# A recommendation tower on one core: pair products packed into five slots instead of six

### Which function is being tuned?

```
e = jnp.stack([tbl_0[ids[:, 0]], ..., tbl_25[ids[:, 25]]], axis=1)
T = jnp.concatenate([dense[:, None, :], embs], axis=1)
Z = jnp.einsum('bnd,bmd->bnm', T, T)
iu0, iu1 = jnp.triu_indices(N, k=1)
z = Z[:, iu0, iu1]
h = jnp.concatenate([z, r_dense], axis=1)
h = jnp.maximum(h @ W_top1 + b_top1, 0.0)      # 479 -> 512
h = jnp.maximum(h @ W_top2 + b_top2, 0.0)      # 512 -> 256
y = h @ W_top3                                 # 256 -> 1
```

### Which lines change?

Pairs gets five slots in place of six. The order of columns in vecs is turned round: the sixteen gathered vectors come first, then the dense vector, then the ten looked-up ones; the five spare columns hold the first five gathered vectors again. Those come from the turned part 0, so evacuate makes two copies there on VectorE, a 128x320 one (line 170) and then the old one (line 171), which alone signals. The memset of spare columns on VectorE, the zeroing of pairs on ScalarE and ScalarE's second copies of columns 0 and 1 are gone.

spread copies seven pieces. Four cover a band each, 32 partitions and five slots, and so every place of pairs. Three more, of 12, 23 and 5 partitions, overwrite parts of bands whose products stand elsewhere; each waits until its band is written (under_dve, under_act). Each piece is two copies an engine.

```diff
-LOW = 3
-SLOTS = (V - LOW) // 4
-DENSE = NH
-COPIES = 2
+DENSE = NG
+FOUND = NG + 1
+COPIES = QUAD - V
+SLOTS = 5
+PIECES = [(0, 0, 7, 5, QUAD), (1, 0, 12, 5, QUAD), (2, 0, 17, 5, QUAD), (3, 0, 22, 5, QUAD),
+          (2, 0, 22, 5, 12), (3, 0, 2, 5, 23), (1, 1, 1, 4, 5)]
...
-            at = DENSE + 1 + k * 2 * PART
+            at = k * 2 * PART
+            if k == 0:
+                copy(vecs[:, half, :, :, V:QUAD].rearrange("p g j f -> p j g f"), src[:, :, :, 0:COPIES])
             return copy(vecs[:, half, :, :, at:at + 2 * PART].rearrange("p g j f -> p j g f"), src)
...
+        def spread(engine, copy, h, quads, under, done, part):
             tile = h // PER_TILE
+            for i in part:
+                q, slot, first, n, rows_kept = PIECES[i]
+                if i >= 4:
+                    engine.wait_ge(under, (len(PIECES) - 1) * h + q + 1)
                 for j in quads:
+                    cols = products_of(h)[QUAD * j:QUAD * j + rows_kept, :, first:first + n]
+                    dst = pairs[QUAD * q:QUAD * q + rows_kept, tile % 2, slot:slot + n, samples(h, j)]
+                    copied = copy(dst, cols.rearrange("p g t -> p t g"))
+                copied.then_inc(under if i < len(PIECES) - 1 else done, 1)
...
-            nc.vector.memset(vecs[:, :, :, :, V + COPIES:QUAD], 0.0).then_inc(pad_zero, 1)
-            dve.wait_ge(pairs_zero, 1)
...
+                if 1 < t < TILES - 1:
+                    turned_out(h + 1, 0)
                 products(h)
                 if t >= 2:
                     third_layer(t - 2)
+                if t + 1 == TILES:
                     turned_out(h + 1, 0)
                 first_layer(t - 1, 0)
-                products(h + 1)
                 if t + 1 < TILES:
                     turned_out(h + 2, 0)
+                products(h + 1, range(0, 4))
                 first_layer(t - 1, 2)
+                products(h + 1, range(4, len(PIECES)))
                 second_layer(t - 1)
...
-                if f < COPIES:
-                    copy(column(V + f), found(f))
-                copy(column(f), found(f)).then_inc(found_out, 1)
+                copy(column(FOUND + f), found(f)).then_inc(found_out, 1)
```

More of the change, by code:

```diff
@@ L145, in program @@
         dots_ready = sem("dots_ready")
-        first_dve = sem("first_dve")
-        first_act = sem("first_act")
+        under_dve = sem("under_dve")
+        under_act = sem("under_act")
         pairs_dve = sem("pairs_dve")
@@ L384, in _ @@
                 dot_products(h)
-                if t >= 2:
+                if t == 1:
+                    transposes(h + 1, 1)
+                    dense_layer(0, 1)
+                    first_layer(0, 0)
+                elif t + 1 < TILES:
+                    transposes(h + 1, 0)
+                    transposes(h + 1, 1)
+                    third_layer(t - 2)
+                    first_layer(t - 1, 0)
+                else:
                     third_layer(t - 2)
@@ L397, in _ @@
                     transposes(h + 2, 0)
+                    transposes(h + 2, 1)
                 first_layer(t - 1, 2)
[L399 to L400 removed]
                 first_layer(t - 1, 3)
@@ L435, in turned_out, with products @@
                     evacuate(copy, n).then_inc(vecs_dve, 1)
-            def products(h):
+            def products(h, part=range(len(PIECES))):
                 dve.wait_ge(dots_ready, h + 1)
-                spread(dve, copy, h, (0, 1), first_dve, pairs_dve)
+                spread(dve, copy, h, (0, 1), under_dve, pairs_dve, part)
             def first_layer(t, i):
@@ L538, in last_found @@
                 halves = slice(part * EARLY, part * EARLY + EARLY)
-                copy(column(NH - 1)[:, halves], found(NH - 1)[:, halves]).then_inc(columns_ready, 1)
+                copy(column(FOUND + NH - 1)[:, halves], found(NH - 1)[:, halves]).then_inc(columns_ready, 1)
             def turned_out(half, k):
@@ L545, in turned_out, with products @@
                     evacuate(copy, n).then_inc(vecs_act, 1)
-            def products(h):
+            def products(h, part=range(len(PIECES))):
                 act.wait_ge(dots_ready, h + 1)
-                spread(act, copy, h, (2, 3), first_act, pairs_act)
+                spread(act, copy, h, (2, 3), under_act, pairs_act, part)
             def first_layer(t, i):
@@ L619 @@
     w1 = x["W_top1"]
-    ref_number = [f + 1 for f in HOT] + [0] + [f + 1 for f in GATHERED]
+    ref_number = [f + 1 for f in GATHERED] + [0] + [f + 1 for f in HOT]
     pair_row = {pair: r for r, pair in enumerate(zip(*np.triu_indices(V, k=1)))}
+    kept = {}
+    for q, slot, col, n, rows_kept in PIECES:
+        for row in range(rows_kept):
+            for t in range(n):
+                kept[QUAD * q + row, slot + t] = (row % V, col + t)
+    place = {}
+    for at, (n, m) in kept.items():
+        if n != m:
+            place.setdefault((min(n, m), max(n, m)), at)
     w1_pairs = np.zeros((P, SLOTS, H1), w1.dtype)
@@ L624 @@
         for n in range(m):
-            if m < LOW:
-                at = (n, m - 1)
-            else:
-                slot, quad = divmod(m - LOW, 4)
-                row = V + n if n < 2 and quad == 0 and slot < 2 else n
-                at = (QUAD * quad + row, slot)
-            w1_pairs[at] = w1[pair_row[tuple(sorted((ref_number[n], ref_number[m])))]]
+            w1_pairs[place[n, m]] = w1[pair_row[tuple(sorted((ref_number[n], ref_number[m])))]]
     n_pairs = V * F // 2
```

33 lines of the change are left out of this document (6 added, 27 removed).

### What does the profiler show before the change?

The page is one execution under the profiler, slowest core; times in us unless marked ns, Lnnn a source line. Parts: engine busy times, 40 slices in busy tenths (PEclk is TensorE's granted clock), DMA queues, the critical chain, the costliest instruction groups (busy, mean ns, idle before and its releaser), DMA issues.

```text
span 114.4 us, 3712 instructions
## 1 busy us (share of the span) xinstructions
PE 104.2 (91%) x1596; PEld 87.9 (77%) x1596; DVE 76.7 (67%) x142; ACT 75.3 (66%) x167; POOL 66.3 (58%) x71
## 2 busy tenths in 40 slices
PE   4998979999999997978779699999999999899992
PEld 4966856857886874766668698989999899789990
DVE  4599999899999999995558364717455392712110
ACT  5679999999999999963628584717455373620111
POOL 2777878777787777787777677777766000000000
DMA  3799894775858789982122112122112000000000
GB/s 49 240 317 363 291 318 118 274 190 205 255 132 304 206 188 316 394 309 63 49 70 56 52 46 75 46 52 72 49 52 53 22 0 6 6 0 0 0 0 1
DMA packets 6117, 14.97 MB, mean 131 GB/s; under 512 B 1995, under 2 KB 1995, under 8 KB 5974
## 3 DMA queue, kind: packets, MB, share of 16 engines
q1 hardware_dynamic: 4034, 10.53, 29.1%
q0 software_dynamic: 2048, 4.20, 12.3%
q10 hardware_dynamic: 20, 0.02, 0.1%
HBM read 14.74 MB, written 0.00 MB: 129 GB/s over the span
## 4 chain that ended last, share of the span: by engine, by line
PE 49%; DVE 23%; issue 7%; ACT 3%; DVEq 0%
PE mlp_ps L323 19%; DVE onehot L420 14%; PE dots L297 11%; DVE hot_low L427 7%; PE mlp_ps L335 6%; PE turned L281 6%; PE mlp_ps L313 3%; PE mlp_ps L267 2%; ACT vecs L507 2%; DVE vecs L476 1%; DVE vecs L165 1%; PE mlp_ps L343 1%; ACT hot_high L507 1%; ACT h_sb L557 1%; PE mlp_ps L341 0%
## 5 line engine op out<-in xcount | busy, mean ns | idle before, releaser
L237 POOL DMA_INDIRECT gathered<-table,rows x64 | 65.5, 1024 | 20.8 <-issue 19.2
L420 DVE TENSOR_TENSOR onehot<-mlp_ps,hot_rows_sb 128x1536 fp32r<-128x1536 f32 x20 | 34.1, 1746 | 1.2 <-PE mlp_ps L248 1.2
L183 DVE COPY pairs<-dots 29x96 f32<-29x96 f32 x64 | 16.0, 250 | 17.6 <-PE dots L297 16.8
L507 ACT ACTIVATE pairs<-dots 29x96 f32<-29x96 f32 (+1 forms) x80 | 18.6, 232 | 12.7 <-PE dots L297 11.8
L267 PE MATMUL mlp_ps<-onehot,hot_high 128*128 128x512 f32 (+1 forms) x88 | 24.3, 401 | 2.5 <-DVE onehot L420 1.0
L323 PE MATMUL mlp_ps<-pairs,w1p_sb 128*128 128x128 f32 x192 | 24.2, 276 | 0.5 <-issue 0.5
L323 PEld LDWEIGHTS mlp_ps<-pairs,w1p_sb 128*128 128x128 f32 x192 | 22.7, 192 | 0.7 <-issue 0.7
L267 PEld LDWEIGHTS mlp_ps<-onehot,hot_high 128*128 128x128 f32 x88 | 15.2, 192 | 9.8 <-ACT onehot L526 3.4
L267 PE MATMUL mlp_ps<-onehot,hot_low 128*128 128x512 f32 (+1 forms) x88 | 20.4, 374 | 0.3 <-DVE hot_low L427 0.3
L267 PEld LDWEIGHTS mlp_ps<-onehot,hot_low 128*128 128x128 f32 x88 | 15.4, 188 | 3.4 <-DVE hot_low L427 0.5
L297 PE MATMUL dots<-vecs 128*32 128x27 f32 x1024 | 13.2, 195 | 2.1 <-issue 1.5
(11 more groups left out here) (36 smaller groups left out, 58.7 us busy)
## 6 DMA issues: line engine op xcount, KB each, us to landing
hot_sb<-hot_table SPq DMA_DIRECT2D x10, 512.0 KB, 3.9
wide_ids<-hot_ids SPq DMA_DIRECT2D x10, 256.0 KB, 4.5
w1p_sb<-w_pairs SPq DMA_DIRECT2D x1, 1536.0 KB, 8.9
gathered<-table,rows POOLq DMA_INDIRECT x64, 4.0
w_sb<-w SPq DMA_DIRECT2D x1, 512.0 KB, 11.1
dense_sb<-dense_t SPq DMA_DIRECT2D x1, 256.0 KB, 9.7
w1d_sb<-w_dense SPq DMA_DIRECT2D x1, 256.0 KB, 10.0
ids_sb<-ids_and_base SPq DMA_DIRECT2D x1, 36.0 KB, 1.8
```

The lines of the kernel that those rows point to most:

```text
L183: last = copy(dst, cols.rearrange("p g t -> p t g"))
L237: nc.gpsimd.indirect_dma_start(gathered[:, h, c, :], None, table, bass.IndirectOffsetOnAxis(rows[:, h, c:c + 1].bitcast(u32), 0),).then_in ...
L420: nc.vector.tensor_tensor(onehot[:, f % 2, k:k + n, :], ids_ps(f).unsqueeze(1).to_broadcast([P, n, B]), hot_rows_sb[:, k:k + n].unsqueeze( ...
L507: return nc.scalar.activation(dst, src, ACT.Copy)
```

### How long did it take before?

| what | value |
|---|---|
| time, median of 3 runs | 116.98 us (116.56 to 118.44) |
| the profiled execution | 116.22 us |
| its span, first to last instruction | 114.4 us |
| TensorE clock granted | 1.00 |
| busy: PE, PEld | 104.2 us (91%), 87.9 us (77%) |
| busy: DVE, ACT, POOL | 76.7 us (67%), 75.3 us (66%), 66.3 us (58%) |
| chain that ended last: PE, DVE, issue, ACT | 49%, 23%, 7%, 3% |
| first-layer matmuls with pairs (line 323) | 192 records, 24.2 us |
| copies into pairs on DVE (lines 183, 189) | 64 and 16, 18.9 us |

### Did it help?

Faster: a run takes 1.5% less time than it did.

The changed kernel took **115.08 us** (median of 4 runs, 114.53 to 115.23) against 116.92 us for the kernel before on the same chip: ratio 0.985, 95% interval 0.981 to 0.989. A second comparison gave 114.84 us (6 runs) against 116.55 us (12 runs), ratio 0.986, interval 0.983 to 0.989. So it is 1.4 to 1.5% faster, some 1.7 to 1.8 us; the forecast was 2.3 us and 114.6 us, with a range of 113.2 to 116.5. The prediction had given 0.48 to a change of less than two per cent, which this is. Medians are of all executions; ratios leave out those over 1.5% above the fastest of their kernel.

The account below looks back on a forecast made before the run. TensorE, busy 91% of the span, was taken as the bound, with VectorE's comparisons and late instruction blocks ahead. -3.57 + 0.1 + 0.45 + 0.85 + 0.3 - 0.47 = -2.3 us, so 114.6 us, range 113.2 to 116.5.

Parts of the forecast that it names:

- The slots: First-layer matmuls on TensorE: six slots become five, 0.223 us a block over 16 blocks, -3.57 us.
- The start: Up to dot products 0: what counts is VectorE's last hot_low; net +0.1 us (-0.3 to +0.6).
- VectorE's late start at 21.70: In the lookups: a 0.56 us delay on VectorE, removed as ScalarE loses column copies.
- the late block's clock: Behind dot products 0: the time to the late instruction blocks was taken to start with dot products 0.
- The two waits: TensorE waits in tile 1's second layer, +0.45 us (0.1 to 0.8), and before dot products 7, +0.85 (0.3 to 1.2).
- The product copies: On VectorE and ScalarE: 12 copies of 80 elements and 2 of 64 take 3.42 us a half against 2.48.
- The instruction blocks: Late blocks on TensorE: a boundary moved in dot products 4 costs +0.3 us; a hole at 98.3 goes, -0.47.
- the prediction's own sign: Stated sign of being wrong: holes with "issue" grow or vanish elsewhere on TensorE; no size given.
- The hole at 98.3: A 0.47 us TensorE hole at 98.3 us, expected to go as its boundary moves into the second layer: -0.47.
- the three holes ahead of 65 us: TensorE holes of 0.55, 0.61 and 0.87 us with no semaphore named, taken for instruction blocks coming too late.
- the waits eat more: Rival: dearer copies, tile 2 waiting or another late block leave 0.5 to 1.9 us of gain; chance 0.27.
- The slower rival: Rival: product copies become the bound in three places; gain gone at 0.33 us a copy; chance 0.06.

Follow-up runs that it names:

- second profile: The changed kernel run again with no edit: median 114.84 us (6 runs); TensorE's end in this profile is at 110.64 us.
- The run with the memset moved: The kernel before with VectorE's memset of the padding ahead of the lookups: ratio 1.001 (0.999 to 1.004).
- the split undone: The changed kernel with all seven pieces of a tile's second half ahead of the rectification of blocks three and four, on both engines: ratio 1.018 (1.009 to 1.026).
- first profile: The changed kernel as first measured, against the kernel before: median 115.08 us, ratio 0.985; TensorE's end in this profile is at 111.52 us.
- the shift alone: The changed kernel with 16 idle matmuls behind the warm-up: ratio 0.987 (0.982 to 0.991) from four executions, median of all ten 116.84 us.
- five slots in the old kernel: The kernel before without the sixth slot's first-layer matmuls, copies, zeroing, memset and order unchanged: ratio 0.982 (0.979 to 0.985), span 113.2 us.
- the turned part moved: The changed kernel with VectorE's turned part in tile 3 copied behind four of seven pieces: median 113.48 us, ratio 0.976 (0.970 to 0.983).
- three copies moved: The changed kernel: tile 3's turned part (VectorE) and tile 0's last found column (ScalarE) behind four pieces, tile 1's rectification behind three: 112.83 us, ratio 0.970.
- the idle matmuls ahead of the lookups: The kernel with three copies moved, plus 45 idle matmuls, nine ahead of each of the last five lookups: 112.78 us, ratio 0.968.

### Why was the prediction right, and by how much it was off?

Against the second profile, by starts of dot products (before: 53.72, 68.01, 75.40, 81.87, 89.61, 95.36, end 112.52; changed: 53.03, 67.86, 75.61, 81.84, 89.37, 95.57, end 110.64):

| stretch | forecast us | measured us | what it holds |
|---|---|---|---|
| to dot products 3 | -0.35 | -0.15 | start, 2 blocks |
| 3 to 4 | 0.00 | +0.36 | 2 blocks, wait for the rectified block |
| 4 to 5 | -0.15 | -0.24 | 2 blocks, a late instruction block |
| 5 to 6 | -0.45 | -0.21 | 2 blocks |
| 6 to 7 | +0.40 | +0.45 | 2 blocks, wait for the turned part |
| 7 to the end | -1.81 | -2.09 | 6 blocks, a late instruction block gone |
| sum | -2.36 | -1.88 | |

- *The slots* were right in count and price: 160 records, and a block's pair matmuls behind dot products 7 take 1.11 us where they took 1.34, the 0.22 us forecast. A step between two dot products lost less than 0.45, though, for what follows here.
- *The start* came out near the forecast by two errors that cancel, which is luck. VectorE's late start at 21.70 did go, and its last hot_low starts at 49.74 against 49.69, as forecast. But dot products 0 start 0.69 us earlier, where nearly no move was forecast: they had stood behind the transposes that the memset held, 0.9 us behind the last column (52.81). And the late block's clock doesn't start with them, as the prediction had it, since its packet starts at 53.99 against 54.04: the whole gain went into the hole, and dot products 1 start at 58.00 against 57.97. The run with the memset moved shows the same.
- *The two waits* were right in place, cause and size: 0.82 us idle, 0.90 on the step into dot products 7 (0.85 forecast), taken away by moving the turned part; 0.36 us of idle time, 0.57 on the step into dot products 4 (0.45), taken away by one piece less ahead of the rectification. With the split undone it grows by 1.5 us, as 1.4 was forecast. Tile 2, which the sum had come out even, loses 0.13: the second layer's third matmul starts at 87.83, right behind its rectified block (87.78). The last found column behind ScalarE's 14 copies, which the sum left out, is waited for in two of the profiles (0.33 and 0.37 us).
- *The product copies* were right: 14 on VectorE take 3.52 us (3.42 forecast).
- *The instruction blocks* are the terms that were mis-sized, and by the prediction's own sign (holes that grow or vanish elsewhere) it was wrong about them. The sum had one hole more (+0.3) and one less (-0.47). The hole at 98.3 did go; it was worth 0.73 us, since the twelve pair matmuls around it took 2.07 us where others took 1.34. The new one isn't there. But the three holes ahead of 65 us, which the sum took as they were, have 1.07 + 0.86 + 1.10 us in the second profile against 2.03 before.

By stretch, the 0.48 us between -2.36 and -1.88 are: 0.20 ahead of dot products 3, where 1.0 us more of holes stands against the earlier start; 0.36 up to dot products 4, of which 0.24 are a longer run of dot products 3 and 0.12 the wait; -0.09 up to 5, where the new hole isn't there but the new order (eight transposes, output layer, dense matmuls) takes 0.2 us longer; 0.24 up to 6, of which 0.11 are a longer run of dot products 5 and 0.13 the second layer of tile 2; 0.05 up to 7; and -0.28 behind, for the hole at 98.3. Dot products 3 take 1.78 to 2.08 us in profiles of the same TensorE program; why stayed open. In the first profile the halved clock and the hole in dot products 5 cost another 0.9.

The medians gained 1.7 to 1.8 us, just under the forecast's own range (1.9 to 3.0) and inside that of the rival "the waits eat more" (0.5 to 1.9). Of that rival's reasons the late blocks took part, and tile 2's wait with 0.13 us: a copy of 80 elements costs 0.25 us from start to start and not 0.264, a front copy 0.41 and not 0.60. The slower rival needed 0.33 us a copy. The zeroing of pairs, ScalarE's second column copies and the order of the transposes weren't tried by themselves.

The Trainium skill ("Runtime: NRT & Kernel Launch", section Instruction fetch mechanics) calls the crossing of an instruction block mostly hidden. The runs don't agree for this kernel: with the shift alone, and no work changed, dot products 1 move by 1.29 us, and three or four holes of 0.5 to 1.8 us stand in seven of the thirteen profiles.

### What carries over to other kernels?

Price a cheaper matmul count on the engine that is full, then walk each wait by what stands queued ahead of its signal: here both waits came out to within some 0.1 us, and each went when a few copies were moved from ahead of its signal to behind it. Look for holes without a releaser at equal distances in the instruction stream; time saved just ahead of one is given back, and moving the stream by some idle instructions tells them apart from waits. Where such holes lie on the path, a single profile can mislead (two of the changed kernel end 0.9 us apart), so compare medians, and terms by stretch.

### What did the runs show of the hardware that was not expected?

- The same block comes late by different amounts: the hole behind dot products 0 was 0.89, 1.06, 1.07, 1.18, 1.34 and 1.45 us in six profiles whose TensorE program is the same up to there. From one hole's end to the next, in this stretch, pass 3.64 to 4.20 us, before and after the change. What sets the amount stayed open.
- Behind holes of 1.45 and 1.73 us the granted clock fell to 1.2 GHz (0.54 from 57.00 to 60.60, 0.50 from 71.40 to 74.70); behind holes of 1.71 and 1.77 us in two other kernels' profiles (the shifted stream and five slots in the old kernel) it stayed at 2.4 GHz, though six and three of the nine other executions of these two kernels show a mean clock of 0.971 to 0.985. What decides wasn't tried.
- Idle matmuls of the dot products' shape, all on one place of 32 columns and into one place of PSUM, take 0.68 us from the first of 18 records to the next instruction (nine ahead of each lookup), 38 ns each; dot products 6, on four such places in turn, take 1.08 us for 126 records (second profile), 9 ns each.
- Dot products 6 take 1.08 us where GpSimd's last gather has ended by their start (it ends at 89.24 in the second profile, they start at 89.37) or runs beside them for 0.3 us (the turned part moved), but 1.34 us with three copies moved (start 88.13) and 1.62 us with the idle matmuls ahead of the lookups (start 87.47), where they run beside gathers for longer. Time won ahead of them is in part given back there; what in the gathers costs it wasn't tried.
